# Loading the first value-weight quarter on a second queue, interleaving the first two token tiles, and moving one VectorE addition in the attention loop

**Profile.** One profiled execution on the slowest core, in us unless ns is written; L12 is line 12 of the kernel. 1 busy time (PEld: TensorE's weight loads), 2 busy tenths in 40 slices (PEclk: granted clock), 3 DMA queues, 4 the chain that ended last, 5 costly groups with the idle time before them and its releaser, 6 DMA issues.

```text
span 356.8 us, 6095 instructions; the slowest of 8 cores (354.5 to 356.8 us)
## 1 busy us (share of the span) xinstructions
PE 332.8 (93%) x2116; PEld 295.5 (83%) x2116; DVE 246.7 (69%) x457; ACT 213.0 (60%) x369; POOL 133.2 (37%) x117
## 2 busy tenths in 40 slices
PE   2799999999999999999978999899999999999991
PEld 1488888888898888898867787799999999999980
DVE  4486144546566756868787859899988686778555
ACT  2432154566465657777978957568877566576322
POOL 0649369725365552759867412400000000000002
PEclk9989999999999999999999999999999999999996
DMA  6993488939467283898989251999999999830003
GB/s 203 321 316 112 104 194 227 200 122 190 124 140 188 78 178 99 208 254 210 187 258 306 116 178 57 300 323 328 350 344 335 342 355 328 290 130 2 0 3 122
DMA packets 25276, 72.43 MB, mean 203 GB/s; under 512 B 3429, under 2 KB 8693, under 8 KB 22550
## 3 DMA queue, kind: packets, MB, share of 16 engines
q1 hardware_dynamic: 25242, 71.99, 68.1%
HBM read 64.64 MB, written 7.42 MB: 202 GB/s over the span
## 4 chain that ended last, share of the span: by engine, by line
PE 76%; DVE 8%; issue 7%; ACT 3%; DMA 3%; POOL 1%; SPq 1%; DVEq 0%; ACTq 0%; POOLq 0%
PE bank L635 23%; PE bank L464 17%; PE bank L440 12%; PE bank L672 10%; PE bank L588 5%; PE bank L569 4%; DMA wv_raw<-in_w_v 3%; PE bank L561 3%; DVE probs L1028 2%; ACT pt_hi L777 2%; DVE o_lo L1016 1%; PE bank L511 1%; DVE o_t L1043 1%; PE bank L473 1%; ACT probs L770 1%
## 5 line engine op out<-in xcount | busy, mean ns | idle before, releaser
L1217 POOL TENSOR_TENSOR rstd<-var_eps,neg_half 128x1 f32<-128x1 f32 x10 | 5.7, 573 | 145.3 <-DVE var_eps L899 129.9
L1053 DVE TENSOR_TENSOR pt_lo<-bank,pt_hi 128x256 fp32r<-128x256 f32 x64 | 35.5, 558 | 25.1 <-ACT pt_hi L777 23.8
L983 DVE TENSOR_REDUCE w_max<-gu_raw 128x1 f32<-128x1024 int32 (+1 forms) x44 | 51.9, 1184 | 0.0
L794 ACT ACTIVATE gu_hi<-gu_raw 128x1024 fp32r<-128x1024 int32 (+1 forms) x44 | 45.2, 1035 | 8.7 <-DMA gu_raw<-in_w_gu 8.6
L635 PE MATMUL bank<-yt_hi,gu_hi 128*128 128x256 f32 x344 | 48.2, 283 | 0.3 <-ACT yt_hi L806 0.3
L635 PE MATMUL bank<-yt_lo,gu_hi 128*128 128x256 f32 x344 | 48.3, 283 | 0.0
L635 PEld LDWEIGHTS bank<-yt_hi,gu_hi 128*128 128x128 f32 x344 | 45.4, 191 | 2.1 <-issue 0.6
L1028 DVE CUSTOM_DVE_ANT_0 probs<-bank,mask 128x256 f32<-128x256 f32 x64 | 33.0, 553 | 19.4 <-PE bank L561 19.4
L635 PEld LDWEIGHTS bank<-yt_lo,gu_hi 128*128 128x128 f32 x344 | 44.3, 192 | 0.0
L770 ACT ACTIVATE probs<-probs,neg_max 128x256 f32<-128x256 f32 x64 | 37.6, 613 | 9.2 <-DVE neg_max L1028 7.7
L1244 POOL TENSOR_TENSOR w_lo<-w_raw,w_hi 128x1024 fp32r<-128x1024 f32 x16 | 38.6, 2410 | 1.3
(11 more groups left out here) (108 smaller groups left out, 669.5 us busy)
## 6 DMA issues: line engine op xcount, KB each, us to landing
gu_raw<-in_w_gu SPq DMA_DIRECT2D x21, 1024.0 KB, 11.8
wd_raw<-in_w_down SPq DMA_DIRECT2D x22, 512.0 KB, 13.1
w_raw<-in_w_qk SPq DMA_DIRECT2D x16, 512.0 KB, 5.9
k_stack<-qk_dram SPq DMA_DIRECT2D x24, 256.0 KB, 7.3
wv_raw<-in_w_v SPq DMA_DIRECT2D x8, 512.0 KB, 11.7
qk_dram<-qk_parts SPq DMA_DIRECT2D x16, 256.0 KB, 3.0
wo_raw<-in_w_out SPq DMA_DIRECT2D x8, 512.0 KB, 6.8
q_stack<-qk_dram SPq DMA_DIRECT2D x24, 128.0 KB
```

The lines of the kernel that those rows point to most:

```text
L794: nc.scalar.activation(gu_hi[j % GU_RING][at], gu_raw[n][at], ACT.Copy).then_inc(gu_hi_ready, 1)
L983: nc.vector.tensor_reduce(w_max[:, 3 * j + w:3 * j + w + 1], src, AX.XY if w < 2 else AX.X, ALU.max, apply_absolute_value=True).then_inc(s ...
```

**Old kernel.**

| what | value |
|---|---|
| measured time, median of 3 | 358.54 us (357.79 to 359.22) |
| the profiled execution's own time | 358.55 us |
| its span on the slowest core (core 1); all cores | 356.8 us; 354.5 to 356.8 us |
| TensorE matmul busy | 332.8 us (93%) |
| VectorE / ScalarE / GpSimd busy | 246.7 us (69%) / 213.0 us (60%) / 133.2 us (37%) |
| chain that ended last, by engine | TensorE 76%, VectorE 8%, issue 7%, ScalarE 3%, DMA 3% |
| chain by line: value-weight transfer | 3% |

**Reference program.**

```python
def attn(x, w_qkv, b_qkv, w_out, b_out):          # x: 4 x 512 x 1024
    q, k, v = split(einsum('bsd,od->bso', x, w_qkv) + b_qkv)
    scores = einsum('bhqd,bhkd->bhqk', q, k) / sqrt(32)
    scores = where(causal, scores + slopes[:, None] * positions, -1e9)
    out = einsum('bhqk,bhkd->bhqd', softmax(scores), v)
    return einsum('bsd,od->bso', out, w_out) + b_out
def ffn(x, w_gate, s_gate, w_up, s_up, w_down, s_down):   # inner width 2752
    g = einsum('th,ih->ti', x, w_gate) * s_gate
    u = einsum('th,ih->ti', x, w_up) * s_up
    return einsum('ti,hi->th', silu(g) * u, w_down) * s_down
x = x + layernorm(attn(layernorm(x), ...))
x = x + layernorm(ffn(layernorm(x), ...))
```

**Modification.** SyncE's queue no longer loads the first weight quarter: ScalarE's queue does, after a small activation has brought its table in. The identity matrix is appended to the first token tile in HBM and comes with it; GpSimd copies it out. Tile 1 is loaded before the weight quarters 1, 2 and 3. TensorE runs matmuls on zeros (26, 4 and 2 of 256 columns) ahead of and between its first pieces of work. It transposes tile 1 after six of tile 0's passes on quarters 0 and 1 and does all high-weight passes of tile 1 before tile 0's remaining low-weight passes. ScalarE, VectorE and GpSimd make the operands in a matching order, and GpSimd sets the constant ones. The load of a query or key weight is issued ahead of the spill that stood before it, GpSimd splits the first query block before the third weight, and in the head loop VectorE adds the outputs between the two maxima.

```diff
--- before.py
+++ after.py
@@ -50,6 +50,7 @@
 EARLY = 2
 RAW, GU_RING, WD_RING, H_RING = 6, 4, 8, 8
 LAG, LATE = 2, 8
+FIRST_WARM = (26, 4, 2)
 KEEP_WARM = (18, 2)
 EPS = 1e-5
 SCALE = HD ** -0.5
...
@@ -159,7 +160,8 @@
         o_hi_at = cursor[0]
         o_hi = sb("o_hi", [P, KC, QW], F32R)
         o_lo = sb("o_lo", [P, KC, QW], F32R)
-        x_in = [sb(f"x_in{t}", [P, DIM], F32, at=probs_at + 4 * KB * t) for t in range(TT)]
+        x0_ident = sb("x0_ident", [P, DIM + P], F32, at=probs_at)
+        x_in = [x0_ident[:, 0:DIM]] + [sb(f"x_in{t}", [P, DIM], F32, at=probs_at + 512 + 4 * KB * t)[:] for t in range(1, TT)]
         wv2_raw = sb("wv2_raw", [P, KC, N], F32, at=o_hi_at)
 
 
@@ -202,8 +204,8 @@
         gu_bank = bank[3:7]
         y_banks = [bank[5:7], [bank[7], bank[0]]]
 
-        c_in, ident_loaded, rows_in, rows_k = sem("c_in"), sem("ident_loaded"), sem("rows_in"), sem("rows_k")
-        const_ready, ones_ready, chain = sem("const_ready"), sem("ones_ready"), sem("chain")
+        c_in, ident_ready, rows_in, rows_k = sem("c_in"), sem("ident_ready"), sem("rows_in"), sem("rows_k")
+        const_ready, ones_ready, chain, zeros_ready, table_ready = sem("const_ready"), sem("ones_ready"), sem("chain"), sem("zeros_ready"), sem("table_ready")
         var_ready, rstd_ready = sem("var_ready"), sem("rstd_ready")
         x0_loaded = [sem(f"x0_loaded{n}") for n in range(OH)]
         x_loaded = [sem(f"x_loaded{t}") for t in range(1, TT)]
@@ -311,13 +313,11 @@
                                      qk_dram[s][b][:, part, :].rearrange("(h d) t -> d h t", d=HD)).then_inc(stacked[s][b], 16)
 
             for n in range(OH):
-                sp.dma_start(x_in[0][:, n * N:(n + 1) * N], x[0:P, n * N:(n + 1) * N]).then_inc(x0_loaded[n], 16)
-            sp.dma_start(ident[:], ident_in).then_inc(ident_loaded, 16)
-            load_wv(0, KC // 2 - 1)
+                sp.dma_start(x0_ident[:, n * N:n * N + (N, N + P)[n]], x0[:, n * N:n * N + (N, N + P)[n]]).then_inc(x0_loaded[n], 16)
             for t in range(1, TT):
-                sp.dma_start(x_in[t][:], x[t * P:(t + 1) * P, :]).then_inc(x_loaded[t - 1], 16)
+                sp.dma_start(x_in[t], x[t * P:(t + 1) * P, :]).then_inc(x_loaded[t - 1], 16)
                 if t == 1:
-                    load_wv(KC // 2 - 1, KC // 2)
+                    load_wv(1, KC // 2)
             for n in range(RING):
                 load_wqk(n)
             sp.dma_start(bias_qk[:], b_qk).then_inc(c_in, 16)
@@ -334,8 +334,8 @@
                 sp.dma_start(k_stack[b][3 * HD:3 * HD + 2, :, :].rearrange("p h t -> p (h t)").bitcast(F32),
                              k_rows_dram).then_inc(rows_k, 16)
             for item in range(PRE):
+                load_wqk(item + RING)
                 spill(item)
-                load_wqk(item + RING)
                 gather(item)
 
             for m in range(HEADS):
@@ -343,9 +343,9 @@
                 item = (m + QK_LEAD) // ITEM_STEPS - 1
                 turn = m > 0 and m % ITEM_STEPS == 0 and item < 2 * GROUPS
                 if turn:
-                    spill(item)
                     if item + RING < 2 * GROUPS:
                         load_wqk(item + RING)
+                    spill(item)
                 c = m - WO_FIRST
                 if 0 <= c < KC:
 
@@ -418,15 +418,17 @@
 
         @block.tensor
         def _(pe):
-            pe.wait_ge(ident_loaded, 16)
-
             def values(half, t, first, last, dst):
 
                 order = [(pair, c) for pair in range(PASSES) for c in range(KC)]
-                if half == 0 and t == 0:
+                if half == 0 and t < 2:
 
                     order = [(pair, 2 * k + e) for k in range(KC // 2) for pair in range(2) for e in range(2)]
                     order += [(2, 2 * k + e) for k in (0, 1, 3, 2) for e in range(2)]
+                if half == 0 and t == 0:
+
+                    lows = order[4 * KC // 2:]
+                    order = order[0:4] + lows[0:2] + order[4:16] + lows[2:]
                 for r in range(first, last):
                     pair, c = order[r]
                     if half == 0 and pair < 2 and c % 4 == 0:
@@ -476,13 +478,29 @@
                         tr.then_inc(x_tr, 1)
 
 
+            def first_warm(count):
+                for _ in range(count):
+                    nc.tensor.matmul(proj_bank[0][:, 0:QW], q_stack[1][:, 0, 0:P], q_stack[1][:, 0, :], start=True, stop=True)
+
+            pe.wait_ge(zeros_ready, 1)
+            first_warm(FIRST_WARM[0])
+            pe.wait_ge(ident_ready, 1)
             transpose_x(0)
-            for t in range(TT - 1):
-                wait(pe, v_lo_ready, t - 1)
-                cut = VP // 2 if t else VP - KC // 2
-                values(0, t, 0, cut, v1_banks[t % 2])
-                transpose_x(t + 1)
-                values(0, t, cut, VP, v1_banks[t % 2])
+            first_warm(FIRST_WARM[1])
+            values(0, 0, 0, 4, v1_banks[0])
+            first_warm(FIRST_WARM[2])
+            values(0, 0, 4, 10, v1_banks[0])
+            transpose_x(1)
+            values(0, 0, 10, 18, v1_banks[0])
+            values(0, 1, 0, 4 * KC // 2, v1_banks[1])
+            values(0, 0, 18, VP, v1_banks[0])
+            values(0, 1, 4 * KC // 2, VP - KC // 2, v1_banks[1])
+            transpose_x(2)
+            values(0, 1, VP - KC // 2, VP, v1_banks[1])
+            pe.wait_ge(v_lo_ready, 1)
+            values(0, 2, 0, VP // 2, v1_banks[0])
+            transpose_x(3)
+            values(0, 2, VP // 2, VP, v1_banks[0])
             pe.wait_ge(xt_hi_ready, 2 * TT)
             pe.wait_ge(xt_lo_ready, 2 * TT)
             queries_keys(0, 0, QK)
@@ -730,11 +748,19 @@
                 nc.scalar.activation(qk_f[s][:], proj_bank[s][:, 0:w], ACT.Identity, bias=bias_qk[:, col:col + 1],
                                      scale=-SCALE if s == 0 else 1.0).then_inc(qk_out, 1)
 
-            for k in range(KC // 2):
-                if k < 2:
-                    x_high(0, k)
-                split_wv(k)
-            for t in range(1, TT):
+            act.wait_ge(const_ready, 1)
+            nc.scalar.activation(sq_bias[:, 0:1], neg_half[:], ACT.Copy).then_inc(table_ready, 1)
+            nc.scalar.dma_start(wv_raw[:, 0:2, :], w_v[0, 0]).then_inc(wv_loaded[0], 16)
+            split_wv(0)
+            for k in range(2):
+                x_high(0, k)
+            split_wv(1)
+            split_wv(2)
+            x_high(1, 0)
+            split_wv(3)
+            x_high(1, 1)
+            values_high(0, 0)
+            for t in range(2, TT):
                 for k in range(2):
                     x_high(t, k)
                 values_high(0, t - 1)
@@ -943,26 +969,34 @@
                 nc.vector.tensor_scalar(x_mean[:, t:t + 1], mean_var[:, norm % STATS, 0:1], 1.0, None, ALU.mult).then_inc(x_mean_ready, 1)
 
             nc.vector.memset(neg_half[:], -0.5).then_inc(const_ready, 1)
-            norm = statistics(halves_of(x_in[0]), [(loaded, 16) for loaded in x0_loaded])
+            def input_stats(t):
+                return statistics(halves_of(x_in[t]), [(loaded, 16) for loaded in x0_loaded] if t == 0 else [(x_loaded[t - 1], 16), ()])
+
+            def low_half_x(t, k):
+                low_half(x_banks[t % 2], xt_hi, xt_lo, t, k, xt_hi_ready, xt_lo_ready)
+
+            norm = input_stats(0)
             normalize(x_in[0], x_in[0], norm, xn_ready)
             keep_mean(norm, 0)
-            nc.vector.memset(v_st[0][:, :, :, 2, :].bitcast(F32), 1.0).then_inc(ones_ready, 1)
-            for t in range(TT):
-
-                if t + 1 < TT and t > 0:
-                    norm = statistics(halves_of(x_in[t + 1]), [(x_loaded[t], 16), ()])
-                low_rows(x_banks[t % 2], xt_hi, xt_lo, t, xt_hi_ready, xt_lo_ready)
-                if t == 0:
-                    norm = statistics(halves_of(x_in[t + 1]), [(x_loaded[t], 16), ()])
-                if t + 1 < TT:
-                    normalize(x_in[t + 1], x_in[t + 1], norm, xn_ready)
-                if t + 1 == TT - 1:
-                    keep_mean(norm, 1)
-                if t == 0:
-                    low_wv(0, KC // 2 - 1)
-                    nc.vector.memset(v_st[1][:, :, :, 2, :].bitcast(F32), 1.0).then_inc(ones_ready, 1)
-                if t >= 1:
-                    values_low(0, t - 1)
+            low_half_x(0, 0)
+            norm = input_stats(1)
+            low_half_x(0, 1)
+            normalize(x_in[1], x_in[1], norm, xn_ready)
+            for k in range(2):
+                low_half_x(1, k)
+            low_wv(0, KC // 2 - 1)
+            norm = input_stats(2)
+            normalize(x_in[2], x_in[2], norm, xn_ready)
+            values_low(0, 0)
+            norm = input_stats(3)
+            for k in range(2):
+                low_half_x(2, k)
+            normalize(x_in[3], x_in[3], norm, xn_ready)
+            keep_mean(norm, 1)
+            values_low(0, 1)
+            for k in range(2):
+                low_half_x(3, k)
```

(24 more changed lines are left out.)

**Estimate beforehand.** Weight arrival was taken as the bound until 20 us, then TensorE up to the head loop. Gains of 3.2, 1 and 0.5 us sum to 4.7 us; less 0.4 us for new waits gives 354.2 us, range 351.3 to 357.2.

**Outcome.** Run time went up by 0.92%.

The changed kernel takes 361.14 us (median of 16) against 357.81 us for the kernel before (median of 16): ratio 1.0092, 95% interval 1.0071 to 1.0112. It is slower by about 3.3 us, where 4.3 us faster had been forecast. The profiled execution took 361.45 us, with spans of 356.1 to 359.5 us on its cores. Ratios leave out the executions in which one die ran at a lower clock than the other, two of the 16 of the changed kernel, above 378 us.

A forecast was written before the change was run, and what follows sets the result against it.

The forecast's parts named there:

- 0.4 us for new waits: Whole kernel: 0.4 us taken off the summed gain of 4.7 us for waits that the change might newly bring.
- The addition between the maxima gains 0.5 us: Head loop: TensorE waits 2.6 us in all for the addition of outputs; adding earlier takes perhaps 0.5 us of it.
- The strongest way to the other side: Later second maximum delays exponentials 0.15 us in each of 32 steps, last quarter no earlier: 360 us; slower had chance 0.05.
- 3.2 us of work come out from behind the last weight quarter: Opening: eight matmuls faster by 1.6 us; tile 1's transposes, 1.11 us, and two low-weight matmuls, 0.45 us, done before the arrival.
- The last quarter can come 1 us earlier: Opening: second queue and no small identity transfer bring the last value-weight quarter, landing at 15.36 us, 1 us earlier; an estimate.
- The matmuls on zeros keep the clock up: Opening: with the fuller start they hold the granted clock, so eight matmuls take 1.8 us instead of 3.46, giving 1.6 us.

**Why the prediction was wrong.**

The forecast was 354.2 us, 4.3 us faster; measured were 361.14 us against 357.81 us, 3.3 us slower. The main cause of the slowdown is the moved addition. The kernel before with that one line moved takes 360.72 us, ratio 1.0066 (1.0046 to 1.0086); the changed kernel with it put back takes 358.91 us, ratio 1.0029, where with it the ratio is 1.0092. It costs 2.3 us either way. Of the 7.6 us between the forecast gain and the measured loss that is the smaller part, 2.8 us with the 0.5 us of gain that had been put on it. The rest, 4.8 us, is the opening. It was to gain 4.2 us, less 0.4 us for new waits, and with the addition put back the kernel is still 1.0 us slower than before.

**"The addition between the maxima gains 0.5 us": the step that failed.** Its first half was right: TensorE's wait for the addition fell from 2.6 to 0.5 us, and head steps 16 to 24 became 0.7 us shorter. But the step was priced from the wait that it removes alone. In the last steps, 24 to 31, six to nine matmuls of the output projection a step are left to fill TensorE's gaps, where steps 0 to 15 have 18 matmuls of projections and steps 16 to 23 have 12, and a step is as long as its chain of maximum, exponential, transpose and split. There the second maximum starts up to 1.19 us after the first and not 0.34 us, because VectorE first waits for ScalarE's copy and then adds. TensorE's wait for the split probabilities on core 7, 172 to 204 us, rose from 0.9 to 2.9 us, and the seven steps from 27.7 to 30.6 us.

**The strongest way to the other side: right mechanism, wrong place.** It had named the later second maximum, at 0.15 us in each of 32 steps, and a last quarter that arrives no earlier, 360 us in all. The second maximum is 0.34 to 0.57 us later in steps 3 to 15 too, but those steps, in which TensorE has no gap to begin with, lost nothing (82.9 us before, 82.8 after, for the first 16); the last seven lost 0.4 us each on average. So that its 360 us came near 361.14 us is in part luck. It had been given a chance of 0.05. The wait that it was weighed against had been read in one sum over 57 to 185 us, which neither sets apart the stretch with little else for TensorE to do nor reaches its end.

**"3.2 us of work come out from behind the last weight quarter": came about, in part for another reason, and was lost ahead of it.** From the end of the last quarter's cast to the start of queries and keys the kernel before takes 17.1 to 18.1 us on its cores, 17.6 us on the median, and the changed kernel 15.1 to 15.2 us on every core: 2.4 us less. The transposes of tile 1, 0.87 us at the full clock, and two matmuls account for 1.3 us. Half of the forecast, 1.6 us, was put on eight matmuls that had taken 3.46 us at a fallen clock. That was read on one core; the granted clock fell there on two of the eight (17 to 20 us), and there the gain is 2.9 to 3.0 us. On core 7 the same eight take 1.9 us; what falls away there is a wait for a low part of the weights that GpSimd makes, 0.3 to 1.0 us on the six cores without the fall. The chain of core 7 of the kernel before goes through it and not through the last quarter:

```profile
16.94 3.31 POOL wv_lo L1237
20.24 0.04 issue
20.29 1.88 PE bank L440 x7
```

What failed is the premise that the first tile is ready as early as before, and with it that the cast of the last quarter follows its arrival. It was not: ScalarE's queue issued the weight quarter at 0.90 us, between SyncE's two halves of the token tile (0.73 and 1.18 us), and the second half, without which nothing can be normalised, landed at 8.5 us and not at 4.5 us. In the records of core 7, 91 packets of the quarter start between 3 and 4 us and none of the second half; that one starts at 4 us and ends after 8 us. The transposes began 4.0 us later. The cast of the last quarter now waits its turn on ScalarE behind the high part of tile 1, which waits for TensorE's transposes: it starts at 18.2 us, 3.4 us after the quarter has landed and 2.8 us later than before. The gain and this loss cancel: queries and keys start at 34.4 us, against 34.0. A cast ahead of the high part of tile 1 wasn't tried. With the quarter back on SyncE's queue, behind the token tile, the half lands earlier, 3.8 us after its issue on core 7 and not 7.3 us, queries and keys start at 31.2 us and the ratio falls from 1.0092 to 1.0052 (1.0027 to 1.0077). The Trainium skill, DMA: Bandwidth & Descriptors, in "Queues, rings and completion order", says that each DMA engine takes turns between queues a packet at a time, a packet being typically 9 to 17 descriptors. An estimate from that: the quarter's 128 rows are eight for each of the 16 engines and would go in one turn. The trace of core 7 agrees, with 91 of the 128 rows started in one microsecond; on core 6 it does so less closely, the quarter's rows taking two microseconds, 49 and 63, and 27 rows of the half starting in the second. In "Issuing engines are not separate DMA queues" it says that starting transfers from several engines saves only the time of issue. Here too the trace agrees: about a microsecond of issue was saved and 4 us of landing lost. Why the last packets of the half trail until after 8 us on core 7, with the other queue empty there since 5 us, stays open.

**"The last quarter can come 1 us earlier": 0.6 us of it came, and was worth nothing.** The term had no row behind it. The quarter lands at 14.8 us on the median of the cores, against 15.35 us before, and its cast starts at 18.2 us. In the kernel with one queue, the additions put back and the spill ahead of the load, it lands at 15.0 us, and its cast starts at 15.3 us, against 15.4 us before. That kernel's queries and keys start 2.5 us earlier than before, nearly all of it the 2.4 us of work taken out from behind the quarter.

**"The matmuls on zeros keep the clock up": wrong.** The granted clock fell to 0.50, that is 1.2 GHz, on all eight cores, from between 8 and 11 us, for 3.4 or 6.8 us: behind the first 26 TensorE had nothing to do from 6.8 us at the latest until the late tile was ready, at 11.0 us on the median. With the weight quarter back on SyncE's queue, where that came at 7.5 us, the clock stayed up on six of the eight cores, so the zeros need an early tile to do their work. Four and two of them stand in the path of the real work, for 0.85 and 0.43 us. Without any of them the ratio is 1.0059 (1.0039 to 1.0079). What they are worth with an early tile wasn't measured.

**"0.4 us for new waits": too little on some cores.** A weight load issued ahead of the spill of the keys made spills of 256 KB take 6.2 us to land on the slowest core, 4.1 us on the median and 2.7 us before, and on two cores the first scores waited for the key stack, 0.7 and 0.9 us. With the quarter on SyncE's queue and the additions put back the ratio was 0.9969; with the spill ahead of the load as well it was 0.9937 (0.9919 to 0.9956), 355.62 us; the two intervals overlap. With these three parts undone, the rest of the change is worth 0.63%, 2.3 us, which fits the 2.4 us of work taken out from behind the last quarter.

**What to carry to other kernels.**

Price a reordering on an in-order engine in the stretch with the least filler: what the moved instruction waits for is now waited for by all behind it, and a sum over the loop hides it. Read a term on every core before pricing it: a wait or a fallen clock on the slowest core may be absent on the others, with something else in its place. When a load is moved to a second queue, ask what its packets delay on the same DMA engines; here the first transfer on the critical path took 3.8 us ahead of the bulk load and 7.3 us beside it. A spill whose data is read back soon is better issued ahead of a bulk load (3.7 against 5.3 us to landing here), and removing a wait at one mark is worth checking at the next, since each of the small faults here was hidden behind the gain or loss of another.

**What the runs showed of the hardware.**

TensorE kept busy early and then left idle lost its clock later. With 26 matmuls on zeros from 1.1 us and work only from 11 us, the granted clock dropped to half at 8 to 11 us on every core; without the zeros no core showed a drop in the opening. With one queue, where work came at 7.5 us, two cores of eight still dropped, and with the additions and the spill put back as well, where it came at 8.1 us, four. In the three kernels with one queue, the four cores on which the clock was still at half after 13 us cast the last quarter at 16.6 to 16.8 us, the other twenty at 14.8 to 15.7 us.

Ahead of its first entry the granted clock didn't tell the pace. On core 7 of the kernel before, 512-column matmuls started every 0.43 us between 10.9 and 15.2 us, with a granted clock of 1.00 in the profile's view; later the same matmuls go at 0.23 us. The first entry of the clock's record on that core is at 15.8 us, and on every core of that kernel and of the one without zeros the pace is 0.43 us ahead of the first entry, which stands at 12.7 to 17.2 us, and 0.23 us behind it. So in these runs a 1.00 ahead of the first entry doesn't tell the clock. On the changed kernel the pace between 13.8 and 15.5 us is the same 0.43 us, at a granted 0.50. The Trainium skill, TensorE: Matmul & The Clock Gate, in "Part 1: The HAM clock gate (the "warmup" mystery)", says that the clock is halved by default, that activity releases it, and that the recorded clock events have been found unreliable at times. The 0.43 us until the first entry agrees with the first two; the entries themselves, where they stand, agree with the pace here.
